# Self-attention normalised two quads ahead, and a feed-forward whose 16-bit words are read in place, with none of its halves made on GpSimd

**Profiler page.** One profiled execution on the slowest core, in us unless ns is written; L12 is line 12 of the kernel. 1 busy time (PEld: TensorE's weight loads), 2 busy tenths in 40 slices (PEclk: granted clock), 3 DMA queues, 4 the chain that ended last, 5 costly groups with the idle time before them and its releaser, 6 DMA issues. The chain is left out here.

```text
span 749.4 us, 18591 instructions
## 1 busy us (share of the span) xinstructions
PE 618.8 (83%) x6652; PEld 526.8 (70%) x6672; DVE 485.6 (65%) x998; ACT 387.4 (52%) x1013; POOL 180.9 (24%) x170
## 2 busy tenths in 40 slices
PE   3387698889898989985987898988989898488586
PEld 2376586778787878763876787787969696344585
DVE  3156366777767776775688757657575747368885
ACT  3167376777777777773431323232323223268883
POOL 4440415151515151500010202212121202040121
PEclk9789799999999999996999999999999999789897
DMA  6569345555645564420200000000000000000011
GB/s 224 126 155 312 88 118 134 135 140 130 146 117 143 126 149 116 115 56 31 83 3 1 2 1 0 0 0 0 0 0 0 0 0 2 8 1 1 1 56 57
DMA packets 33795, 52.00 MB, mean 69 GB/s; under 512 B 5313, under 2 KB 13633, under 8 KB 33761
## 3 DMA queue, kind: packets, MB, share of 16 engines
q1 hardware_dynamic: 29216, 42.75, 22.4%
q10 hardware_dynamic: 4352, 8.39, 4.0%
q0 software_dynamic: 192, 0.39, 0.2%
HBM read 17.96 MB, written 2.10 MB: 27 GB/s over the span
## 5 line engine op out<-in xcount | busy, mean ns | idle before, releaser
L547 ACT ACTIVATE Pr<-pS,nmax 128x256 f32<-128x256 f32 x256 | 119.2, 476 | 61.8 <-DVE nmax L643 60.8
L643 DVE TENSOR_REDUCE nmax<-pS 128x2 f32<-128x512 f32 x128 | 87.8, 687 | 76.3 <-PE pS L404 75.7
L325 POOL TENSOR_TENSOR Qst<-Qraw,rows_of 96x1024 fp32r<-96x1024 f32 x32 | 59.9, 1891 | 92.8 <-DMA Qraw<-QSh 89.9
L414 PE MATMUL pT<-ident,Pr 128*128 128x128 f32 x512 | 77.6, 274 | 0.2 <-ACT Pr L547 0.2
L404 PE MATMUL pS<-Kst,Qst 96*128 96x256 f32 x256 | 60.1, 317 | 15.8 <-POOL Qst L325 10.1
L1017 ACT ACTIVATE a_Pr<-a_Pr 128x512 f32<-128x512 f32 x32 | 20.1, 629 | 80.4 <-DVE a_Pr L1128 80.4
L414 PEld LDWEIGHTS pT<-ident,Pr 128*128 128x128 f32 x512 | 59.6, 141 | 0.4 <-ACT Pr L547 0.4
L404 PEld LDWEIGHTS pS<-Kst,Qst 96*128 96x128 f32 x256 | 40.3, 194 | 25.6 <-issue 15.2
L117 POOL TENSOR_SCALAR a_vare<-a_mv 128x2 f32<-128x2 f32 x15 | 3.3, 217 | 217.9 <-DVE a_mv L110 217.9
L554 ACT ACTIVATE PT<-pT 128x512 f32<-128x512 f32 x64 | 38.2, 598 | 30.2 <-PE pT L414 28.5
L547 ACT ACTIVATION_READ_ACCUMULATOR Pr<-pS,nmax 128x1 f32 x256 | 52.5, 205 | 0.0
(11 more groups left out here) (249 smaller groups left out, 1945.4 us busy)
## 6 DMA issues: line engine op xcount, KB each, us to landing
Kst<-KSh SPq DMA_DIRECT2D x128, 128.0 KB, 2.5
CT<-ctxT ACTq DMA_DIRECT2D x16, 512.0 KB, 5.0
Kst<-KSl SPq DMA_DIRECT2D x64, 128.0 KB, 2.5
Qraw<-QSh SPq DMA_DIRECT2D x60, 64.0 KB, 2.0
X<-x SPq DMA_DIRECT2D x4, 512.0 KB, 9.2
out<-X SPq DMA_DIRECT2D x4, 512.0 KB, 2.9
Qraw<-QSl SPq DMA_DIRECT2D x30, 64.0 KB, 2.0
raw<-awq SPq DMA_DIRECT2D x1, 1024.0 KB, 6.0
```

The source lines that it names most:

```text
L325: last = pool.tensor_tensor(Qst[r][:, :, :, :, h2, :].rearrange("p j g a q -> p (j g a) q"), Qraw[:, :, r].rearrange("p j g a q -> p j (g ...
L414: last = pe.transpose(pT[s % 2][:, t, k, :], Pr[s % 2][:, t, P * k:P * k + P], ident[:, :])
L547: act.activation(Pr[c % 2][:, t, :], pS[c % 2][:, t, :], ACT.Exp, bias=nmax[c % 2][:, t:t + 1], accum_out=rsum[par][:, c // 4, 2 * (c % 4) ...
L643: dve.tensor_reduce(nmax[s % 2][:, :], pS[s % 2][:, :, :], AX.X, ALU.max, negate=True).then_inc(maxed, 1)
```

**Starting point.**

- median of three runs: 747.81 us
- the profiled execution: 751.17 us, span 749.4 us
- busy share: TensorE, VectorE, ScalarE, GpSimd: 83%, 65%, 52%, 24%
- self-attention's quads: about 458 to 644 us
- feed-forward: to the first hidden matmul: 644 to 658 us
- hidden stage: 658 to 694 us
- output stage: 694 to 749 us

**Reference program.**

```python
x = x + xattn(layernorm(x), ctx, ctx)                 # 16 heads of 16; untouched
# self-attention: 32 sequences of 64 tokens, 16 heads of 64, causal
q, k, v = layernorm(x) @ wq, @ wk, @ wv
x = x + (softmax(mask(q k^T / 8)) v) @ wo.T
# feed-forward, 256 -> 1024 -> 256
quantize_a16(a): scale = 32767 / max|a|;  round(a * scale) / scale     # one scale for the whole tensor
quantize_w8_per(w, axis): the same with 127, a scale per row or column
hidden = gelu(quantize_a16(layernorm(x)) @ quantize_w8(W_in) + b_in)
x = x + quantize_a16(hidden) @ quantize_w8(W_out) + b_out
```

**Change tried.** In self-attention `rstd_of(i + 2)`, `statistics(i + 2)` and `normalize(i + 2)` take the place of those of `i + 1`, later in the body; ScalarE copies V part 1 too; `turn` 1 comes ahead of Q part 0, and `turn` 3 ahead of Q part 3; one more body stands outside the loop. In feed-forward the rounded word's lower 16 bits are read in place as an integer, and the step of the weight is applied in the two operations that make the halves; VectorE takes three of eight roundings and all low halves; the maximum over partitions goes through TensorE; outputs of successive groups use different banks, and the output loop is written out.

```diff
-    COPIES = 6
+    BY_ACT = [("Q", 0), ("Q", 2), ("K", 0), ("K", 2), ("V", 0), ("V", 1), ("V", 2)]
+    BY_DVE = [("Q", 1), ("Q", 3), ("K", 1), ("K", 3), ("V", 3)]
...
-                ("X", 0), ("X", 1), ("turn", 0), ("Q", 0), ("turn", 1), ("Q", 1), ("Q", 2), ("weigh", 0),
-                ("turn", 2), ("Q", 3), ("turn", 3), ("K", 0), ("K", 1), ("Y", 0), ("weigh", 1),
+                ("X", 0), ("X", 1), ("turn", 0), ("turn", 1), ("Q", 0), ("Q", 1), ("Q", 2), ("weigh", 0),
+                ("turn", 2), ("turn", 3), ("Q", 3), ("K", 0), ("K", 1), ("Y", 0), ("weigh", 1),
...
-            with eng.Fori(1, QUADS - 1) as i:
+            with eng.Fori(1, QUADS - 2) as i:
                 body(i, False)
+            body(QUADS - 2, False)
             body(QUADS - 1, True)
...
                 first = isinstance(i, int) and i == 0
-                if not last:
-                    statistics(i + 1)
                 shift(i, 0)
                 shift(i, 1)
-                fills("V", 1)
-                if not first:
-                    statistics_of(dve, stats3, mv3, X, i - 1, l3_st, l3_mv, waited)
                 sums(i, 0)
                 sums(i, 1)
-                if not last:
-                    normalize(i + 1)
                 shift(i, 2)
+                shift(i, 3)
                 fills("V", 3)
                 fills("X", 0)
                 fills("X", 1)
-                shift(i, 3)
                 sums(i, 2)
                 sums(i, 3)
+                if two_ahead(i):
+                    statistics(i + 2)
                 fills("Q", 1)
+                if not first:
+                    statistics_of(dve, stats3, mv3, X, i - 1, l3_st, l3_mv, waited)
...
+        def whole(g, f):
+            words = Hid[:, f, tokens(g)].bitcast(I16).rearrange("p (n two) -> p n two", two=2)
+            return words[:, :, 0]
...
-                pool.partition_all_reduce(all_max[n][:, :], part_max[n][:, :], P, RMAX).then_inc(g_max, 1)
...
+            def spread_max(n):
+                pe.wait_ge(g_max, n + 1)
+                pe.transpose(bank[6][0:1, 0:P], part_max[n][:, :], ident[:, :]).then_inc(max_turned, 1)
+                pe.wait_ge(top_found, n + 1)
+                pe.matmul(bank[6][:, 0:1], ones[:, :], top[n][:, :], start=True, stop=True).then_inc(max_spread, 1)
...
-                    act.activation(GT_[f % RING][HI][:, :], Hid[:, f, tokens(g)], ACT.Copy).then_inc(g_hi, 1)
+                    act.activation(GT_[f % RING][HI][:, :], whole(g, f), ACT.Copy, scale=ffn.w_step[:, 1, f:f + 1]
+                                   ).then_inc(g_hi, 1)
...
+            def rounding(n):
+                g, f = n // FK, n % FK
+                if g < GROUPS and f in BY_DVE:
+                    dve.tensor_scalar(Hid[:, f, tokens(g)], Hid[:, f, tokens(g)], a_scale[1][:, 0:1], ROUND,
+                                      ALU.mult, ALU.add).then_inc(h_rounded_dve, 1)
+            def low_part(g, f):
+                dve.wait_ge(g_hi, FK * g + f + 1)
+                dve.scalar_tensor_tensor(GT_[f % RING][LO][:, :], whole(g, f), ffn.w_step[:, 1, f:f + 1],
+                                         f32(GT_[f % RING][HI][:, :]), ALU.mult, ALU.subtract).then_inc(g_lo, 1)
```

More of the change, by code:

```diff
@@ L12 @@
 BF16 = mybir.dt.bfloat16
+I16 = mybir.dt.int16
 RMAX = bass.bass_isa.ReduceOp.max
@@ L829, in steps, with two_ahead @@
             body(0, False)
-            with eng.Fori(1, QUADS - 1) as i:
+            with eng.Fori(1, QUADS - 2) as i:
                 body(i, False)
+            body(QUADS - 2, False)
             body(QUADS - 1, True)
+        def two_ahead(i):
+            return not isinstance(i, int) or i + 2 < QUADS
         block = ctx.enter_context(nc.Block())
@@ L856, in _ @@
             rstd_of(0)
+            rstd_of(1)
             def body(i, last):
-                if not last:
-                    rstd_of(i + 1)
+                for s in range(4):
+                    divide(i, s)
+                if two_ahead(i):
+                    rstd_of(i + 2)
                 if not (isinstance(i, int) and i == 0):
                     rstd_of_quad(pool, vare3, rstd3, mv3, half, i - 1, l3_mv, l3_ve, l3_rs, waited)
-                for s in range(4):
-                    divide(i, s)
             steps(pool, body)
@@ L879, in bank_read @@
                 else:
-                    pe.wait_ge(by_dve if part % 2 else by_act, COPIES * quad + "QKV".index(kind) * 2 + part // 2 + 1)
+                    done, order = (by_act, BY_ACT) if (kind, part) in BY_ACT else (by_dve, BY_DVE)
+                    pe.wait_ge(done, len(order) * quad + order.index((kind, part)) + 1)
             def fill(bank, kind, part, quad):
@@ L907, in score @@
                 if t == 0:
-                    pe.wait_ge(by_act, COPIES * i + 4)
-                    pe.wait_ge(by_dve, COPIES * i + 4)
+                    pe.wait_ge(by_act, len(BY_ACT) * i + 4)
+                    pe.wait_ge(by_dve, len(BY_DVE) * i + 4)
                 after(pe, o_lo, 2 * (4 * i + 2 * t - 2))
@@ L937, in weigh @@
                 if t == 0:
-                    pe.wait_ge(by_act, COPIES * (i + 1))
-                    pe.wait_ge(by_dve, COPIES * (i + 1))
+                    pe.wait_ge(by_act, len(BY_ACT) * (i + 1))
+                    pe.wait_ge(by_dve, len(BY_DVE) * (i + 1))
                 after(pe, o_lo, 2 * (4 * i + 2 * t))
@@ L1036, in _ @@
                     x_high(r, part, r % 2)
-                elif part % 2 == 0:
+                elif (kind, part) in BY_ACT:
                     copy(r, kind, part, r % 2, None)
@@ L1051, in body @@
                 exps(i, 1)
+                fills("V", 1)
+                exps(i, 2)
                 fills("V", 2)
-                exps(i, 2)
+                exps(i, 3)
                 fills("X", 0)
@@ L1056, in body @@
                 copy_turned(i, 0)
+                copy_turned(i, 1)
                 fills("Q", 0)
-                exps(i, 3)
-                copy_turned(i, 1)
                 fills("Q", 2)
@@ L1063, in body @@
                 copy_turned(i, 2)
+                copy_turned(i, 3)
                 fills("K", 0)
-                copy_turned(i, 3)
                 o_high(i, 2)
@@ L1200, in _ @@
                     x_low(0, part, r % 2)
-                elif part % 2:
+                elif (kind, part) in BY_DVE:
                     copy(r, kind, part, r % 2, None)
+            statistics(1)
+            normalize(1)
             def body(i, last):
@@ L1238, in body @@
                     rows_max(1)
-                else:
-                    last_norm(i - 1)
                 o_low(i, 0)
@@ L1245, in body @@
                     w_scales()
+                else:
+                    last_norm(i - 1)
+                if two_ahead(i):
+                    normalize(i + 2)
                 fills("K", 1)
@@ L1249, in body @@
                 fills("Y", 0)
-                if first:
-                    round_w(1)
                 o_low(i, 2)
@@ L1254, in body @@
                 fills("K", 3)
+                if first:
+                    round_w(1)
                 fills("Y", 1)
@@ L1285, in feed_forward @@
         part_max = [sb(f"part_max_{n}", [P, 1], F32) for n in "xh"]
-        all_max = [sb(f"all_max_{n}", [P, 1], F32) for n in "xh"]
+        top = [sb(f"top_{n}", [1, 1], F32) for n in "xh"]
+        ones = sb("ones", [1, P], F32)
         a_max = [sb(f"a_max_{n}", [P, 1], F32) for n in "xh"]
@@ L1293, in feed_forward @@
         RING = FK
-        BY_POOL = (3, 7)
+        BY_DVE = (1, 4, 6)
         GT_ = [[sb(f"G{r}{s}", [P, G], F32R) for s in "hl"] for r in range(RING)]
@@ L1306, in feed_forward @@
         x_max, g_max, scaled, biased = sem("x_max"), sem("g_max"), sem("scaled"), sem("biased")
+        max_turned, top_found, max_spread, ones_made = sem("max_turned"), sem("top"), sem("max_spread"), sem("ones_made")
         rounded, x_turned, x_hi, x_lo = sem("rounded"), sem("x_turned"), sem("x_hi"), sem("x_lo")
         first, gelu_done, h_max = sem("first"), sem("gelu"), sem("h_max")
-        h_rounded, h_scaled, g_hi, g_lo = sem("h_rounded"), sem("h_scaled"), sem("g_hi"), sem("g_lo")
-        g_lo_pool = sem("g_lo_pool")
-        second, y_done, stored = sem("second"), sem("y"), sem("stored")
+        h_rounded, h_rounded_dve, g_hi, g_lo = sem("h_rounded"), sem("h_rounded_dve"), sem("g_hi"), sem("g_lo")
+        second, tile_done, y_done, stored = sem("second"), sem("tile_done"), sem("y"), sem("stored")
         block = ctx.enter_context(nc.Block())
@@ L1323, in tokens, with wait_rounded, out_tile @@
             return bass.ds(G * g, G)
-        def wait_low(eng, g, f):
-            if f in BY_POOL:
-                eng.wait_ge(g_lo_pool, len(BY_POOL) * g + BY_POOL.index(f) + 1)
-            else:
[L1330 to L1335, removed]
+        def whole(g, f):
+            words = Hid[:, f, tokens(g)].bitcast(I16).rearrange("p (n two) -> p n two", two=2)
+            return words[:, :, 0]
```

(108 more changed lines are left out.)

**Effect.** The edit saved 5.6% of the run time.

The kernel after takes 707.38 us (median of four runs, 706.37 to 710.21) against 747.64 us before: a ratio of 0.9435, with a 95% interval of 0.9402 to 0.9468. By the medians that is 40 us, by the ratio 42 us, and more than twice the 18 us that were forecast (730 us after 747.8). The profiled execution took 707.11 us, with a span of 705.3 us; that of the kernel before had 751.17 us and a span of 749.4 us, so the two traces lie 44 us apart.

What follows compares the result with a forecast made beforehand. TensorE was taken to pace self-attention, ScalarE and VectorE in turn the output stage. Gains of 9 + 3 - 0.7 + 9, about 20 us, less 2 us for issue, gave 730 us, range 721 to 740 us.

Steps and rivals of the forecast that it cites:

- the cost of issue: Written-out bodies: issuing them was to cost 2 us, taken off the summed gain of about 20 us.
- The size of self-attention's gain, 9 us: Self-attention: six bodies with a next quad to prepare win about 2 us each, say 9 us after new small waits.
- new small waits: Self-attention: waits expected to appear after the change, taken off the bodies' gain to leave say 9 us.
- The first maximum over partitions: Feed-forward: two small TensorE steps and a reduction take 1.6 us instead of 4.65 us, winning 3 us.
- The second maximum: Feed-forward: the second maximum, 0.7 us before the change, was to lose about as much.
- The output stage, forecast 9 us: Feed-forward's output: groups fall from about 11.3 to 9.2 us, four win 8 us; the shorter start wins 1 us more.
- the 0.6 us of waiting that made it 9.2 us: Output stage: some waiting between ScalarE and VectorE, raising a group from 8.6 us of work each to 9.2 us.
- VectorE's 1.3 us stretches: Output stage: VectorE's stretches of 1.3 us beside GpSimd were to go with the change.
- The way to the other side: Output stage: half-speed 16-bit reads add 21 us, giving about 758 us; slower by over 1% had chance 0.03.

**Why the prediction was wrong in size, and right in direction.**

The measured 707.4 us lie far below the range of 721 to 740 us. Against the terms of the sum the miss is 16 us in self-attention, 2 to 4 us in the output stage and 2 us in the cost of issue.

**The main cause.** In self-attention TensorE is the engine that sets the pace, and it waited for VectorE, which prepared the next quad's rows (statistics and normalisation) in the middle of this quad's softmax. Made two quads ahead, late in the body, that preparation is off the path. Alone, in the kernel before, this takes the time from 749.6 to 733.6 us; taken out of the kernel after, it leaves 723.8 us instead of 707.4. So it is worth 16 us from either side, with an interval of 4 to 5 us to each side. The new self-attention as a whole gives 27 us (723.2 us with the old feed-forward); the other 11 us are the order of copies, subtractions and turns. Feed-forward gives 15 us.

**What bounds the kernel there.** The prediction named TensorE's waits for the copy of V, the normalised rows and the low half of the transposed rows, and said that all three would shrink. They did: a loop body has 0.7 us of idle TensorE instead of 3.1, with the same 31.3 us of work at full clock. With the preparation alone moved, the wait for the rows is gone and that for V is 0.6 us, but that for the low half keeps its 0.6 us; it is the new order that shortens it.

**The size of self-attention's gain, 9 us, was the step that failed; it measured 25.3 us in the traces.** The prediction took six bodies at 2 us and cut that down. By the windows of the two traces:
- The bodies gained 2.4 us each from idle time, not 2; six of them make 14 us. The cut to 9 us for "new small waits" had no row behind it, and no such waits came.
- Four of six loop bodies of before were 1.1 to 1.5 us longer than the other two (about 35.5 and 36.0 against 34.4 us) at a granted clock of 0.95, with the same idle time. Inside one of them TensorE had just been busy for only 3.35 of 6 us; then it worked without a gap and at 0.86. After the change no body of self-attention falls below 1.00, which is 5 us more. With the preparation two quads ahead alone all six bodies already had full clock; with only that put back three of six had 0.95 again. The prediction did not price the clock at all, though the windows showed it. The same waits, with 3.36 of 6 us busy, left the two short bodies of before at 1.00, so they make a fall possible and do not settle it. The Trainium skill says in "TensorE: Matmul & The Clock Gate", section "Part 1: The HAM clock gate", that the slow clock is the default and that activity releases it; the trace agrees in that the clock fell beside idle time and came back in gapless work. The Trainium skill's same page says in "HAM oscillation" that work after a long wait for a transfer starts cold; here the waits were of 0.6 to 1.5 us, three close together, and only four of the six bodies turned slow.
- The first quad (38.8 to 34.9 us between its first subtraction and the next quad's) and the last one (25.1 to 22.6 us between its predecessor's last row addition and its own) were left out of the count. They gave 6 us, of which 1.5 us are clock: the last quad had 0.93 and now has 1.00. The stretch ahead of the first subtraction became 0.7 us longer.

**The first maximum over partitions.** Forecast: 1.6 us by two small TensorE steps in place of GpSimd's 4.65 us. It takes 2.22 us; the stretch up to the first hidden matmul became 2.8 us shorter, since a reciprocal left the path as well, where 3 us were forecast. The second maximum went from 0.74 to 1.30 us, where as much as 0.7 us more was forecast. Both terms nearly held.

**The output stage, forecast 9 us, measured 13.2 us**, or 11.4 us against two other traces of the old feed-forward, whose last group had full clock. That ScalarE's and VectorE's work for a slice sets the pace was right: with all roundings on ScalarE the kernel took 714.2 us, 7 us more by the ratios, at 9.8 us a group. The size was off in two ways. Listed durations were added up, to 8.6 us a group, but VectorE's operations start closer together than they last: 0.40 us for a rounding or a row addition and 0.66 us for a low half, so 3 x 0.40 + 8 x 0.66 + 4 x 0.40 = 8.1 us, which is the measured 8.06 us a group. And the 0.6 us of waiting that made it 9.2 us did not come. Before, the groups were 11.6 and 11.3 us apart. The prediction also did not speak of the alternating banks: with one set of banks again the kernel took 721.2 us, 12 us more, because TensorE and VectorE then wait for each other at each change of group. Each of the two edits taken out costs a large part of the gain; their prices cannot be added. GpSimd's absence was given weight through VectorE's 1.3 us stretches beside it. The old kernel without GpSimd's halves was 2 us faster (ratio 0.9973, 0.2 to 3.9 us), and its groups were 10.2 us apart; so this had some weight, and its share in the new loop is not known.

**Two us for issue in the written-out bodies.** There was no such cost: the body outside the loop took 31.9 us and those in it 32.0 us.

**The way to the other side,** half speed for every second 16-bit word, did not come: the halves take 720 and 744 ns against 628 and 689 ns. Its price does not add up either: 21 us more with the 9 us not won and no other gain make 769 us, and with the other gains kept about 760 us, not 758.

What stays open is how the 11 us of self-attention that the order of copies, subtractions and turns gave (282.9 to 271.9 us in the traces) divide among these edits; they were not run one by one. Nor was it parted how much of the 16 us comes from the place of the preparation and how much from its shorter normalisation away from GpSimd's divisions (0.73 instead of 1.90 us a body). The old order of row additions was not tried with the new loop and one set of banks. And no run shows why the same waits left two of six bodies at full clock.

**What to carry to other kernels.**

Where one engine sets the pace, look at what its helper has in its queue ahead of the operation that is waited for, and move what is needed only next round out of the way, a round earlier if it must be. Price the waits in every body, the first and the last too, and add what the granted clock gives back, from windows of one body each: two lengths of the same body are a sign of it. For a stream of operations on one engine add up the distances between their starts, not their listed durations, and give consecutive groups different output banks before expecting an engine's saved work to show.

**What the runs showed of the hardware that was not expected.**

- VectorE's normalisation of 128x256 fp32 values in SBUF took up to 1129 ns beside GpSimd's divisions in the kernel before and 408 ns without them in the kernel after. Subtractions that read PSUM kept their 690 ns beside such divisions. The Trainium skill's "SBUF — State Buffer", section "SBUF: two separate sides", says that VectorE and GpSimd share one pair of ports as an exclusive lock; the trace agrees in that two normalisations beside two divisions took 1.90 us together, and 0.73 us alone.
- After waits of 0.6 to 1.5 us, three of them within 4 us, the granted clock fell (0.90, then 0.86 in windows) in four of six bodies and stayed at 1.00 in the other two. The pattern of slow and full bodies was the same in a second trace with the same self-attention. With 1.2 us of idle time a body all six stayed at 1.00.
- ScalarE's operations on 128x512 values are listed with 0.71 us and start 0.61 us apart; VectorE's low halves are listed with 0.74 us and start 0.66 us apart.
- GpSimd's first maximum over partitions came 4.49 us after VectorE's result, its second 0.55 us after it.
